# Longer runs of turned probabilities, and the turned context kept in device memory, in an eight-stage attention network on one core

## The chip, the cores and the metric

The kernel runs on one core of one Trainium2 chip. The metric is the device time of one execution in microseconds, as the median of several runs.

## The reference, cut to what matters

Four blocks follow each other on x (16 batches, 128 tokens, 256 wide) with a context ctx (16, 128, 192). Block 0 and block 3 are self attention, cross attention and a gated feed-forward; block 1 is a cross attention with eight heads of 256; block 2 is one cross attention. All is float32.

```
def attention(x, ctx, Wq, Wk, Wv, Wo, bo):       # 16 heads of 64
    q = (x @ Wq).reshape(b, n, HEADS, D_HEAD)
    k = (ctx @ Wk).reshape(b, m, HEADS, D_HEAD)
    v = (ctx @ Wv).reshape(b, m, HEADS, D_HEAD)
    sim = jnp.einsum('bihd,bjhd->bhij', q, k) * SCALE
    attn = jax.nn.softmax(sim, axis=-1)
    out = jnp.einsum('bhij,bjhd->bihd', attn, v).reshape(b, n, HEADS * D_HEAD)
    return out @ Wo + bo
...
h = layernorm(x, ln1_g, ln1_b);  x = attention(h, h, a1_...) + x          # self
h = layernorm(x, ln2_g, ln2_b);  x = attention(h, context, a2_...) + x    # cross
h = layernorm(x, ln3_g, ln3_b);  u, gate = jnp.split(h @ ff_Wp + ff_bp, 2, axis=-1)
x = u * jax.nn.gelu(gate, approximate=False) @ ff_Wo + ff_bo + x          # feed-forward
```

The context is the same in every block. What a cross stage needs of it is its transpose, since TensorE contracts over partitions.

## The kernel before, in words

The network is eight stages, numbered 0 to 7: `KIND = [SELF, CROSS, FF, L1, CROSS, SELF, CROSS, FF]`. L1 is the eight-head block. Each stage goes over eight groups of two batches; a body is the work on one group, and body (4,3) is group 3 of stage 4. Bodies 1 to 5 of a stage are a hardware loop; body 0, the last but one (left = 1) and the last (left = 0) are written out. There is no planner: every engine has its own hand-written order, and semaphores tie them together.

Products at full precision are made of three fast ones: each operand is split into a rounded high part and a rest (`hTh` and `hTl` of the normalised x, `cTh` and `cTl` of the context, `WAh` and `WAl` of the weights). Turns (transposes through TensorE against `ident`), scores and `weigh` take plain float32.

A body of a self or cross stage does the attention of its own group and, interleaved with it, the projections of the next group, twelve pieces: pieces 0 to 7 make Q (even) and K (odd), 8 to 11 make V. For a cross group K and V come from `cTh` and `cTl`. In TensorE's order (`attention`, line 1489 on) a body is: turns of the probabilities of quads 0 and 1 (a quad is four 128x128 tiles, four instructions), piece 0, turn 2, piece 1, turn 3, pieces 2 and 3, `weigh(0)`, `weigh(1)`, scores of the second half, pieces 4 and 5, then pieces 6 to 9 with one turn behind each, `weigh(2)`, `weigh(3)`, scores of the next group's first half, pieces 10 and 11, and a tail. The tail (`tail_order`) merges the heads with the output weights (M0 and M1, one per batch, 24 matmuls each) and turns what the group after next needs: X0 and X1, the normalised x of two batches, and for a cross group C0 and C1, its context. So (4,1) turns the context of group 3, (5,7) that of group 1 of stage 6, and the last L1 body that of (4,0); the opening of stage 4 turns that of (4,1).

The pieces and the turns of X and C share two PSUM banks, psG0 and psG1, as a ring; `g_drained[k]` counts how often bank k was emptied. ScalarE and VectorE empty them.

A quad's path before its turn: scores in psS, maxima on VectorE (L991), four exponentials on ScalarE (L619), a reciprocal on VectorE (`reciprocals`, L1000), the scaling on GpSimd (`normalise`, L530), the turn on TensorE (L1434), a copy to `PA` on VectorE (L1005). In a tail the exponentials of the next group's quads 2 and 3 come behind X0 and X1 on ScalarE, the reciprocals of quads 0 and 1 behind X0 and those of 2 and 3 behind X1 on VectorE.

The context comes raw from device memory into `cRaw` on SP's queue (L465, L466), is turned on TensorE (L1408), copied to `cTh` on ScalarE (L603), and `cTl` is made on VectorE (L971). There is one `cTh` and one `cTl`. The L1 stage has tiles of its own for the context and leaves those two alone. SP's queue carries also the weights of the next stage, issued behind body 0.

## Time and profile before

| | |
|---|---|
| median of 3 runs | 2013.77 us (2012.14, 2013.77, 2017.98) |
| profiled execution, its own time | 2012.0 us |
| span of the profile | 2010.2 us |
| busy: TensorE, VectorE, ScalarE, GpSimd | 98%, 68%, 55%, 28% |
| TensorE's share of the chain that ended last | 91% |
| DMA | 50.99 MB, 25 GB/s over the span |

The span runs from the first to the last instruction of the profiled execution; the time of the execution is a little longer. A busy TensorE is not TensorE at its peak, since matmuls overlap: what a matmul takes from the path is the distance to the start of the next.

### The profile page before, as it was taken

Reading aid. Unit: us, or ns where it says so; the run is one execution under the profiler, and the core shown is the slowest. Engines: PE = TensorE matmul, PEld = TensorE weight load, DVE = VectorE, ACT = ScalarE, POOL = GpSimd, SP = SyncE. Lnnn points to the kernel's source line nnn. Section 1 sums busy time; section 2 is a strip of 40 time slices with the busy share of each in tenths; the row PEclk is TensorE's granted clock in tenths of the full one; section 3 lists DMA queues with packets and bytes.
Section 4 is the critical chain, followed back from the end, with each engine's and each line's share of the span. In section 5 each row is a group of like instructions: output and inputs, shape, how many; then the busy total and the mean of one; then the engine's idle time right before and its main releaser. Section 6 shows DMA issues by size and latency. Waiting matters only on the chain.

```text
span 2010.2 us, 49269 instructions
## 1 busy us (share of the span) xinstructions
PE 1966.9 (98%) x17632; PEld 1828.2 (91%) x17632; DVE 1357.8 (68%) x3701; ACT 1113.4 (55%) x4054; POOL 562.8 (28%) x552
## 2 busy tenths in 40 slices
PE   7999999999989999999989999999999999998999
PEld 6999999999989988888879999999999999998999
DVE  6776677777676643444478777776666777777765
ACT  5555566565554434545356656665555666566443
POOL 1222232222333311101012222422222322224333
PEclk9999999999999999999999999999999999999999
DMA  4300002000040030000002000002000020000000
GB/s 150 90 0 0 0 7 69 12 5 10 1 149 25 1 85 12 6 10 5 6 12 96 6 10 5 2 22 70 0 0 0 7 75 6 10 5 2 12 16 16
DMA packets 37268, 50.99 MB, mean 25 GB/s; under 512 B 10401, under 2 KB 31905, under 8 KB 35745
## 3 DMA queue, kind: packets, MB, share of 16 engines
q1 hardware_dynamic: 36722, 48.25, 8.0%
q8 instruction: 72, 1.18, 0.2%
q10 hardware_dynamic: 432, 1.21, 0.2%
q14 instruction: 42, 0.34, 0.1%
HBM read 47.36 MB, written 2.10 MB: 25 GB/s over the span
## 4 chain that ended last, share of the span: by engine, by line
PE 91%; DVE 4%; ACT 3%; issue 1%; POOL 1%; DMA 0%; DVEq 0%; SPq 0%
PE psG L1388 12%; PE psG L1390 11%; PE psG L1389 11%; PE psS L1434 7%; PE psS L1483 7%; PE psO L1518 7%; PE psO L1388 5%; PE psO L1390 5%; PE psO L1389 5%; PE psS L1390 3%; PE psS L1389 3%; PE psS L1388 3%; PE psO L1679 1%; ACT Pr L619 1%; PE psS L1658 1%; PE psS L1654 1%
## 5 line engine op out<-in xcount | busy, mean ns | idle before, releaser
L530 POOL TENSOR_TENSOR Pr<-Pr,rsum 128x512 f32<-128x512 f32 x352 | 374.0, 1076 | 1243.1 <-DVE rsum L1000 1241.0
L619 ACT ACTIVATE Pr<-psS,negmax 128x128 f32<-128x128 f32 x1408 | 496.8, 395 | 109.2 <-DVE negmax L991 109.2
L1388 PE MATMUL psG<-hTh,WAh 128*128 128x256 f32 x1088 | 324.5, 298 | 7.7 <-DVE hTl L959 5.9
L619 ACT ACTIVATION_READ_ACCUMULATOR Pr<-psS,negmax 128x1 f32 x1408 | 331.7, 236 | 0.0
L1390 PE MATMUL psG<-hTh,WAl 128*128 128x256 f32 x1088 | 308.6, 284 | 0.0
L1389 PE MATMUL psG<-hTl,WAh 128*128 128x256 f32 x1088 | 308.3, 283 | 0.0
L991 DVE TENSOR_REDUCE negmax<-psS 128x4 f32<-128x512 f32 x352 | 223.4, 682 | 108.0 <-PE psS L1483 85.0
L1388 PE MATMUL psO<-WBh,Oh 128*128 128x256 f32 x864 | 251.4, 291 | 0.0
L1005 DVE COPY big<-psS 128x512 f32<-128x512 f32 x320 | 215.4, 685 | 46.9 <-PE psS L1434 44.7
L1390 PE MATMUL psO<-WBh,Ol 128*128 128x256 f32 x864 | 244.4, 283 | 0.0
L1389 PE MATMUL psO<-WBl,Oh 128*128 128x256 f32 x864 | 244.2, 283 | 0.0
L1388 PEld LDWEIGHTS psG<-hTh,WAh 128*128 128x128 f32 x1088 | 208.7, 192 | 14.6 <-DVE hTl L959 6.5
L1434 PE MATMUL psS<-ident,Pr 128*128 128x128 f32 x1408 | 205.8, 274 | 9.3 <-POOL Pr L530 9.3
L1389 PEld LDWEIGHTS psG<-hTl,WAh 128*128 128x128 f32 x1088 | 209.1, 192 | 0.0
L1390 PEld LDWEIGHTS psG<-hTh,WAl 128*128 128x128 f32 x1088 | 208.6, 192 | 0.0
L1434 PEld LDWEIGHTS psS<-ident,Pr 128*128 128x128 f32 x1408 | 162.8, 140 | 31.3 <-POOL Pr L530 11.9
L1483 PE MATMUL psS<-big 64*128 64x128 f32 x2560 | 164.4, 278 | 1.8 <-DVE big L1005 1.8
L1389 PEld LDWEIGHTS psO<-WBl,Oh 128*128 128x128 f32 x864 | 165.6, 192 | 0.1
L1388 PEld LDWEIGHTS psO<-WBh,Oh 128*128 128x128 f32 x864 | 165.3, 191 | 0.2
L1390 PEld LDWEIGHTS psO<-WBh,Ol 128*128 128x128 f32 x864 | 165.2, 191 | 0.0
L1483 PEld LDWEIGHTS psS<-big 64*128 64x128 f32 x2560 | 149.1, 188 | 15.6 <-issue 13.0
L1518 PE MATMUL psO<-big 128*64 128x128 f32 x2560 | 159.7, 277 | 1.6 <-DVE big L1005 1.6
(179 smaller groups left out, 4446.7 us busy)
## 6 DMA issues: line engine op xcount, KB each, us to landing
cRaw<-in_ctx SPq DMA_DIRECT2D x32, 192.0 KB, 2.4
raw<-in_L_xattn_Wq SPq DMA_DIRECT2D x3, 1024.0 KB, 5.1
raw<-in_L_xattn_Wo SPq DMA_DIRECT2D x3, 1024.0 KB, 12.2
raw<-in_L_xattn_a_Wq SPq DMA_DIRECT2D x2, 1024.0 KB, 5.6
raw<-in_L_xattn_a_Wo SPq DMA_DIRECT2D x2, 1024.0 KB, 14.3
cRaw<-in_ctx SPq DMA_DIRECT2D x32, 64.0 KB, 2.2
raw<-in_L_xattn_ff_Wp SPq DMA_DIRECT2D x1, 2048.0 KB, 7.7
raw<-in_L_xattn_Wq SPq DMA_DIRECT2D x1, 2048.0 KB, 7.4
```

The source lines that it names most:

```text
L530: pool.tensor_tensor(p4, p4, rsum[:, i % 4, :].unsqueeze(2).to_broadcast([P, 4, P]), ALU.mult).then_inc(p_ready, 1)
L619: ins = act.activation(Pr[:, i % 4, h * P:(h + 1) * P], scores[:, h * P:(h + 1) * P], ACT.Exp, bias=negmax[:, i % 4, h:h + 1], accum_out=e ...
L991: dve.reduce_max(negmax[:, i % 4, :], scores, AX_X, negate=True).then_inc(max_ready, 1)
L1005: dve.tensor_copy(PA[:, i % 4, :], psS[i % 4][:, :]).then_inc(pt_ready, 1)
L1388: pe.matmul(ps, lh, rh, start=start, stop=False)
L1389: pe.matmul(ps, lh, rl, start=False, stop=False)
L1390: return pe.matmul(ps, ll, rh, start=False, stop=stop)
L1434: ins = pe.transpose(ps[:, h * P:(h + 1) * P], Pr[:, i % 4, h * P:(h + 1) * P], ident[:, :])
L1483: ins = pe.matmul(psS[2 * (j % 2) + e][:, at:at + P], Q[rows, 2 * j + p, tok], K[rows, 2 * j + p, tok], start=True, stop=True)
L1518: ins = pe.matmul(psO[j % 2][e * HD:(e + 1) * HD, at:at + P], V[:, b, h * HD:(h + 1) * HD], PA[:, 2 * (j % 2) + e, at:at + P], start=True, ...
L1654: pe.matmul(ps[:, p * GT:(p + 1) * GT], TT[:, H1 + 2 * j + p, tok], cB[:, b, :, :].rearrange("p e n -> p (e n)"), start=False, stop=False, ...
L1658: ins = pe.matmul(ps[:, h * P:(h + 1) * P], TT[:, 4 * j + h, tok], cA[:, tok], start=False, stop=True, skip_group_check=True)
```

## The change

TensorE's order: the turns of quads 0 to 3 stand in one run of sixteen ahead of pieces 0 to 3, and in the second half pieces 4 to 7 run on, then turns 4 and 5, piece 8, turns 6 and 7, piece 9. VectorE's order follows: `low_o` of the second output comes ahead of the copy of quad 4, and the reciprocals of the next group's quads 0 to 3 come at four places instead of two.

The context: stage 1 turns it as before, and at the end of each body that did so SP stores `cTh` and `cTl` (256 KB each) to device memory (`keep_context`). Stages 4 and 6 no longer turn it; SP reads both tiles back (`fetch_context`) once the last piece that used the old ones is through, and TensorE waits for them ahead of piece 1.

```diff
+def turned(ph):
+    return KIND[ph] == CROSS and CROSS not in KIND[:ph]
+def reloaded(ph):
+    return KIND[ph] == CROSS and not turned(ph)
...
-    return ["X0", "M0", "X1", "C0", "M1", "C1"] if KIND[nxt[0]] == CROSS else ["X0", "M0", "X1", "M1"]
+    return ["X0", "M0", "X1", "C0", "M1", "C1"] if turned(nxt[0]) else ["X0", "M0", "X1", "M1"]
...
+            def keep_context(g):
+                sp.dma_start(kept_hi[bass.ds(g, 1), :, :, :].rearrange("g p c n -> p (g c) n"), cTh[:, :, :].bitcast(F32)).then_inc(context_kept, 16)
+                sp.dma_start(kept_lo[bass.ds(g, 1), :, :, :].rearrange("g p c n -> p (g c) n"), cTl[:, :, :].bitcast(F32)).then_inc(context_kept, 16)
+            def fetch_context(g):
+                sp.wait_ge(context_kept, 32 * GROUPS)
+                sp.dma_start(cTh[:, :, :].bitcast(F32), kept_hi[bass.ds(g, 1), :, :, :].rearrange("g p c n -> p (g c) n")).then_inc(context_back, 16)
+                sp.dma_start(cTl[:, :, :].bitcast(F32), kept_lo[bass.ds(g, 1), :, :, :].rearrange("g p c n -> p (g c) n")).then_inc(context_back, 16)
...
-                elif nxt and KIND[nxt[0]] == CROSS:
+                elif nxt and turned(nxt[0]):
                     load_context(*nxt)
+                    for k in (0, 1):
+                        sp.wait_ge(g_drained[k], halves_before(ph, g) + body_uses(ph, left) // 2)
+                    keep_context(nxt[1])
+                elif nxt and reloaded(nxt[0]):
+                    sp.wait_ge(g_full, uses_before(ph, g) + 12 * bool(projected(ph, g, left)))
+                    fetch_context(nxt[1])
...
                 if attends(ph) and ph and not attends(ph - 1):
-                    load_context(ph, 1)
+                    sp.wait_ge(g_full, G_BASE[ph])
+                    fetch_context(1)
...
+                    if not opens(g):
+                        act.wait_ge(context_kept, 32 * g)
...
-                    drain_turned(ph, g, 4)
+                    low_o(ph, g, 1)
                     reciprocals(ph, g, 7)
-                    low_o(ph, g, 1)
                     if opens(g):
                         low_b(ph, 0)
+                    drain_turned(ph, g, 4)
...
                     drain_v(proj[0], 1, ub + 10)
+                    reciprocals(*proj, 0)
                     score_maxima(*proj, 2)
                     score_maxima(*proj, 3)
+                    reciprocals(*proj, 1)
...
                     if use in ("X0", "X1") and proj:
-                        for i in range(2):
-                            reciprocals(*proj, 2 * b + i)
+                        reciprocals(*proj, 2 + b)
...
                 def piece(k):
+                    if k == 1 and reloaded(proj[0]):
+                        pe.wait_ge(context_back, 32 * (reloads_before(*proj) + 1))
...
-                turn_probabilities(ph, g, 0)
-                turn_probabilities(ph, g, 1)
-                if ph == 0 and opens(g):
-                    turn_probabilities(ph, g, 2)
-                    turn_probabilities(ph, g, 3)
+                for i in range(4):
+                    turn_probabilities(ph, g, i)
                 if opens(g) and opening_uses(ph):
                     pe.wait_ge(second_split, 2 * (ph > 0) + 2)
-                pe.wait_ge(g_drained[1], hb - (KIND[proj[0]] == CROSS))
-                piece(0)
-                if not (ph == 0 and opens(g)):
-                    turn_probabilities(ph, g, 2)
-                piece(1)
-                if not (ph == 0 and opens(g)):
-                    turn_probabilities(ph, g, 3)
-                piece(2)
-                piece(3)
+                pe.wait_ge(g_drained[1], hb - turned(proj[0]))
+                for k in range(4):
+                    piece(k)
                 weigh(0)
                 weigh(1)
                 scores(ph, g, 1)
-                piece(4)
-                piece(5)
-                for i in range(4, 8):
-                    piece(i + 2)
-                    turn_probabilities(ph, g, i)
+                for k in range(4, 8):
+                    piece(k)
+                turn_probabilities(ph, g, 4)
+                turn_probabilities(ph, g, 5)
+                piece(8)
+                turn_probabilities(ph, g, 6)
+                turn_probabilities(ph, g, 7)
+                piece(9)
                 weigh(2)
                 weigh(3)
```

## Rows read from the trace of the kernel before

**Rows 1.** The page's chain that ended last, its shares by engine.
```profile
PE 91%; DVE 4%; ACT 3%; issue 1%; POOL 1%; DMA 0%; DVEq 0%; SPq 0%
```

**Rows 2.** Windows: length, busy us of each engine (count), granted clock, DMA.
```profile
13.00:17.00 4.00, 3.89 (x18) 3.90 (x19) 2.95 (x5) 2.60 (x3) 0.00 (x0) 1.00 1.05 395
550.00:553.40 3.40, 3.40 (x31) 3.19 (x29) 2.08 (x5) 0.15 (x1) 2.31 (x2) 1.00 0.00 0
...
1092.55:1226.50 133.95, 133.95 (x1298) 125.90 (x1297) 98.39 (x261) 80.03 (x324) 37.83 (x37) 1.00 0.04 10
```

**Rows 3.** Timeline of TensorE (start, us), the tail of body (4,2).
```profile
1155.22 0.38 PE L1400 MATMUL psG<-ident,Z 128*128 128x128 f32 x2
1155.44 0.38 PE L1408 MATMUL psG<-ident,cRaw 128*128 128x128 f32 x2
```

**Rows 4.** Timeline of TensorE, the start of body (4,3).
```profile
1158.76 1.04 PE L1434 MATMUL psS<-ident,Pr 128*128 128x128 f32 x8
...
1160.82 0.28 PE L1389 MATMUL psG<-hTl,WAh 128*128 128x256 f32 x1
1160.94 0.29 PE L1390 MATMUL psG<-hTh,WAl 128*128 128x256 f32 x1
1161.07 0.60 PE L1434 MATMUL psS<-ident,Pr 128*128 128x128 f32 x4
1161.42 0.36 PE L1388 MATMUL psG<-cTh,WAh 128*128 128x256 f32 x1
1161.62 0.28 PE L1389 MATMUL psG<-cTl,WAh 128*128 128x256 f32 x1
```

**Rows 5.** Instructions on cRaw: count, duration ns (lowest, median, highest), starts.
```profile
L1408 PE MATMUL psG<-ident,cRaw x128: 270/273/328, 280.4 to 1809.2; 128*128 128x128 f32 x128
```

**Rows 6.** Timeline of TensorE, body (1,7).
```profile
551.09 1.91 PE L1434 MATMUL psS<-ident,Pr 128*128 128x128 f32 x16
```

**Rows 7.** Timeline of TensorE, body (4,3), both halves.
```profile
1165.64 0.28 PE L1449 MATMUL psG<-cTl,WAh 128*128 128x256 f32 x1
1165.85 1.97 PE L1518 MATMUL psO<-big 128*64 128x128 f32 x32
...
1176.89 0.39 PE L1466 MATMUL psG<-WAh,cTl 128*128 128x512 f32 x1
1177.12 0.60 PE L1434 MATMUL psS<-ident,Pr 128*128 128x128 f32 x4
```

**Rows 8.** Timeline of GpSimd; the releaser and its idle time in brackets.
```profile
1057.87 1.04 POOL L530 TENSOR_TENSOR Pr<-Pr,rsum 128x512 f32<-128x512 f32 x1 [0.57 <-DVE rsum L1000]
...
1157.84 2.04 POOL L530 TENSOR_TENSOR Pr<-Pr,rsum 128x512 f32<-128x512 f32 x2 [0.51 <-DVE rsum L1000]
...
1173.52 3.17 POOL L530 TENSOR_TENSOR Pr<-Pr,rsum 128x512 f32<-128x512 f32 x3 [0.16 <-DVE rsum L1000]
...
1294.21 3.02 POOL L530 TENSOR_TENSOR Pr<-Pr,rsum 128x512 f32<-128x512 f32 x2 [0.45 <-DVE rsum L1000]
...
1574.54 3.02 POOL L530 TENSOR_TENSOR Pr<-Pr,rsum 128x512 f32<-128x512 f32 x2 [0.45 <-DVE rsum L1000]
```

**Rows 9.** Timeline of VectorE, reciprocals 2 and 3 of body (4,3).
```profile
1157.59 0.46 DVE L1000 RECIPROCAL rsum<-esum 128x4 f32<-128x4 f32 x2
```

**Rows 10.** Timeline of TensorE at the borders of stages.
```profile
1036.42 0.35 PE L1388 MATMUL psG<-hTh,WAh 128*128 128x256 f32 x1 [0.44 <-DVE cTl L971]
...
1058.53 0.35 PE L1388 MATMUL psG<-hTh,WAh 128*128 128x256 f32 x1 [0.78 <-DVE cTl L971]
...
1298.28 0.36 PE L1388 MATMUL psG<-hTh,WAh 128*128 128x256 f32 x1
...
1571.06 0.41 PE L1408 MATMUL psG<-ident,cRaw 128*128 128x128 f32 x2 [0.74 <-DVE hTl L959]
...
1579.01 0.36 PE L1388 MATMUL psG<-hTh,WAh 128*128 128x256 f32 x1
```

**Rows 11.** DMA issues: tile, queue, count, size each, median us to landing.
```profile
out_x<-X SPq DMA_DIRECT2D x8, 256.0 KB, 2.2
```

More of the change, by code:

```diff
@@ L84 @@
 O_USES = [{SELF: 4, CROSS: 4, FF: 0, L1: 4}[k] for k in KIND]
-PREP_USES = {SELF: 2, CROSS: 4, FF: 2, L1: 2}
+PREP_USES = [4 if k == CROSS and CROSS not in KIND[:n] else 2 for n, k in enumerate(KIND)]
 A_CHUNKS = [{SELF: 6, CROSS: 6, FF: 4, L1: 0}[k] for k in KIND]
 B_CHUNKS = [{SELF: 2, CROSS: 2, FF: 2, L1: 0}[k] for k in KIND]
+def turned(ph):
+    return KIND[ph] == CROSS and CROSS not in KIND[:ph]
+def reloaded(ph):
+    return KIND[ph] == CROSS and not turned(ph)
 def before(counts, ph):
@@ L134, in prep_uses @@
 def prep_uses(group):
-    return PREP_USES[KIND[group[0]]] if group else 0
+    return PREP_USES[group[0]] if group else 0
 def l1_order(left):
     if left == 0:
-        return ["M0", "X0", "X1", "M1", "C0", "C1"]
+        return ["M0", "X0", "X1", "M1"]
     order = ["T0", "T1", "T2", "M0", "T3", "C0", "T4", "M1", "C1", "T5"]
@@ L169, in context_uses @@
 def context_uses(ph):
-    return 2 * (KIND[ph] == CROSS)
+    return 2 * turned(ph)
 def opening_uses(ph):
     if attends(ph) and not (ph and attends(ph - 1)):
-        return 12 + context_uses(ph) + (PREP_USES[KIND[ph]] if ph == 0 else 0)
+        return 12 + context_uses(ph) + (PREP_USES[ph] if ph == 0 else 0)
     return 10 if KIND[ph] == L1 else 0
@@ L218, in context_preps_before, with reloads_before @@
     return GROUPS * sum(k in (CROSS, L1) for k in KIND[:ph]) + g
+def reloads_before(ph, g):
+    return GROUPS * sum(reloaded(p) for p in range(ph)) + g
 def norms_before(ph, g):
@@ L316, in build @@
         stored = sem("stored")
+        context_kept, context_back = sem("context_kept"), sem("context_back")
         ident_ready = sem("ident_ready")
@@ L462, in load_context @@
                     sp.wait_ge(c_turned, 2 * n)
-                if ph == L1PH + 1 and opens(g):
-                    sp.wait_ge(cu_copied, GROUPS)
                 sp.dma_start(cRaw[:, :, 0:DC], src).then_inc(context_loaded, 16)
                 sp.dma_start(cRaw[:, :, DC:2 * P], src[:, :, P:DC]).then_inc(context_loaded, 16)
+            def keep_context(g):
[5 more added lines that the diff above has]
+                sp.dma_start(cTl[:, :, :].bitcast(F32), kept_lo[bass.ds(g, 1), :, :, :].rearrange("g p c n -> p (g c) n")).then_inc(context_back, 16)
             def body(ph, g, left):
@@ L609, in turn_x, with turn_c @@
                     turn_x_batch(ph, b, first[0] + b, (first[1] + b) % 2)
-            def turn_c(ph, first):
+            def turn_c(ph, g, first):
                 for b in range(2):
-                    turn_c_batch(ph, b, first[0] + b, (first[1] + b) % 2)
+                    turn_c_batch(ph, g, b, first[0] + b, (first[1] + b) % 2)
             def exps(ph, g, i, scores):
@@ L740, in attention @@
                     if use[0] in "XC":
-                        turn = turn_x_batch if use[0] == "X" else turn_c_batch
-                        turn(nxt[0], int(use[1]), ub + p0 + k, k % 2)
+                        if use[0] == "X":
+                            turn_x_batch(nxt[0], int(use[1]), ub + p0 + k, k % 2)
+                        else:
+                            turn_c_batch(*nxt, int(use[1]), ub + p0 + k, k % 2)
                     if proj and use in ("X0", "X1"):
@@ L1155, in attention @@
                     drain_v(proj[0], 1, ub + 10)
+                    reciprocals(*proj, 0)
                     score_maxima(*proj, 2)
                     score_maxima(*proj, 3)
+                    reciprocals(*proj, 1)
                     if not nxt:
-                        for i in range(3):
-                            reciprocals(*proj, i)
+                        reciprocals(*proj, 2)
                 order = tail_order(nxt if proj else None)
@@ L1280, in reassociated @@
                     score_maxima(ph, g + 1, 0)
-                else:
-                    turn_c(*nxt, (ub + at("C0"), 0))
                 if left >= 2:
@@ L1733, in reassociated @@
                     turn_c_batch(ph, g + 1, 1, at("C1"), free)
-                else:
-                    turn_c(*nxt, at("C0"), free)
                 if left:
@@ L1837, in _ @@
                     for k in range(7):
+                        if k == 4 and reloaded(ph):
+                            pe.wait_ge(context_back, 32 * (reloads_before(ph, 0) + 1))
                         project(ph, k % 4, k, free, k >= 4)
@@ L1846, in _ @@
                         values(ph, k % 2, (k - 8) // 2, k, free)
-                    if KIND[ph] == CROSS:
-                        turn_c(ph, 1, 12, free)
-                    else:
+                    if KIND[ph] != CROSS:
                         turn_second(ph)
```

13 lines of the change are left out of this document (6 added, 7 removed).

## The prediction

> **What bounds the kernel now.** I read the page's chain first, then windows of single stretches, then TensorE's instructions in order of time, and last the engines around them. The chain that ended last is 91% TensorE [rows 1]. The windows say it more sharply: over four whole cross bodies, 133.95 us, TensorE is busy for 133.95 us, and the granted clock is 1.00 [rows 2]. So a steady body costs what TensorE's instructions cost from start to start, and the other engines count only at stage borders. The reader is to see that the duration of one matmul (0.27 us for a turn, [rows 5]) is a latency with overlap; I price by the distance between starts.
>
> **Context turns removed.** In the tail of a steady cross body two turns of Z start at 1155.22 and two of cRaw at 1155.44 [rows 3]: 0.22 for two. A run of eight turns spans 1.04 us, of which 0.27 is the last one's latency, so 0.77 / 7 = 0.11 each [rows 4]; the run of sixteen spans 1.91, and 1.64 / 15 = 0.109 [rows 6]. A turned group needs four turns of cRaw, 0.436 us. Stages 4 and 6 lose them in all sixteen groups, 64 of the 128 instructions [rows 5]. Twelve groups are made in steady bodies (4,0) to (4,5) and (6,0) to (6,5): 12 x 0.436 = **-5.2 us**. One is made in (5,7): **-0.4**. The other three stand at waits and are priced below. The copies of ScalarE and VectorE that go with them lie beside TensorE, which never waits in those windows.
>
> **Turns in runs.** This part looks large: seven runs in a body become three, in 38 bodies. Does the edge of a run cost anything? From the last matmul before a run of four (1160.94) to the second matmul behind it (1161.62) are 0.68 us; less two pitches of 0.12 that is 0.44, again 0.11 for each turn [rows 4]. The second matmul behind a run comes late (0.20 behind the first), but the first comes early, 0.03 behind the last turn, and the two cancel. So **0** for the merging. One edge is new: values (512 columns) straight into `weigh`. A 256-column matmul is followed by `weigh` after 0.21, its pitch of 0.12 and 0.09 more; the 512-column pitch is 0.23 [rows 7], so I take 0.32, which the edge that goes balances. The bounds are 0.23 (nothing more) and 0.44 (both rows added): -3.4 to +4.6 us over 38 bodies.
>
> **Do the moved turns now wait?** Turn 2 was 2.31 us behind turn 0 (1158.76, 1161.07, [rows 4]) and will be 0.87 behind it, turn 3 will be 1.31 behind. GpSimd scales quads 2 and 3 as a pair, 1157.84 to 1159.88 [rows 8]. But reciprocal 2 moves up to X0, and quad 2 with it. Reciprocals 2 and 3 end at 1158.05 together, and only the third waits for its exponentials there [rows 9]; one scaling of 1.02 behind that ends at 1159.1. With cRaw's turns gone turn 0 comes at 1158.32 and turn 3 at 1159.63. Slack 0.5 us: **0**. If that cover were gone, each 0.1 us of wait would come up in 24 bodies (six each of stages 0, 4, 5 and 6), 2.4 us. In the second half pieces 4 to 7 run on, then turns 4 and 5, piece 8, turns 6 and 7: turn 6 keeps its place, 1177.12 [rows 7], turn 7 follows at 1177.56, and quads 5 to 7 are scaled by 1176.69 [rows 8]: **0**.
>
> **The body behind the last but one.** Ahead of it VectorE has a weight chunk between X0 and X1, and GpSimd's scaling takes 1.51 instead of 1.02 beside it: a pair from 1294.21 in (4,7) takes 3.02 [rows 8]. Quad 3 is then scaled by about 1295.8; pieces start 0.36 behind turn 3 at 1296.2, pieces 0 and 1 take 1.52 and 1.44, and piece 2 starts at 1299.2 against 1298.28, less 0.08 for the longer second pitch [rows 10]. **+0.8 us**: turn 3 used to stand behind two pieces, which hid this. In (5,6) cRaw's turns stood at waits for VectorE, 0.90 us at the first (its row names 0.74 of it) and 0.26 at the second, so removing them frees 0.44 + 1.16 = 1.6 us. But quad 3 is scaled from 1574.54 + 0.05 on, by 1576.1 [rows 8], so piece 2 starts at 1576.1 + 0.36 + 1.52 + 1.2 = 1579.2, and it did start at 1579.01 [rows 10]: the stall goes to turn 3, **+0.1**. In (0,6), whose context is still turned, reciprocal 2 waits some 0.15 us for its exponentials and pushes X1: **+0.2**.
>
> **Opening of stage 4.** The last L1 body ends with two batches of context at 1034.79 and 1035.54, and the projection starts behind a wait for cTl at 1036.42 [rows 10]. Now piece 0 can start at 1034.79: its operands are ready, its bank is drained. 1.63 and 0.07 for the pitch: **-1.7 us**. Behind the opening four more turns go, and a second wait for cTl, up to 1058.53 [rows 10]; but quad 3 is scaled from 1057.87 to 1058.91 [rows 8], so turn 3 starts at 1058.95 and piece 0 at 1059.3, with both moved turns behind it instead of ahead. Counting 0.87 for them, the old order stood at 1059.4: **-0.1**.
>
> **The transfers.** `fetch_context` waits for piece 11, which ends one merge (24 matmuls, 3.0 us) ahead of 1155.22, near 1152.1. It has until piece 1 of the next body, near 1161.5: 9.4 us. A store of 256 KB lands in 2.2 us [rows 11]; for two I take 4.4 us. Not on the path. In the opening the same two have 5.4 us. SP now sits in waits ahead of the weights of the next stage, up to one body, and those are needed five bodies on. ScalarE's new wait for `context_kept` ends 30 us before it comes to it. **0** for all.
>
> **Sum.** -5.2 - 0.4 - 1.7 - 0.1 + 0.8 + 0.1 + 0.2 = **-6.3 us** from the profiled execution's 2012.0: 2005.7. That execution lies 1.8 us under the median of the runs shown, 2013.77, and those spread over 5.8 us; I forecast for the middle of the two, 2012.9: **2006.6 us**, 0.31% less.
>
> **Rivals.**
> *Scaling comes late (slower).* If GpSimd's pair took 3.02 us in every body, from 1157.84 to 1160.86, turn 3 would wait 1.23 us in 24 bodies, +30 us: 2036. For it: it takes 1.51 each in three bodies. Against it: VectorE has no weight chunk in the other tails. It decides from 0.26 us of wait in each of the 24 (6.3 / 24).
> *The same, but mild (no change).* Reciprocal 2 moves but its scaling still ends with the pair at 1159.88, 0.25 behind turn 3's place, +6.0 us: 2012.6.
> *Runs do pay (faster).* If an edge cost the 0.08 that its second pitch shows, four edges in 38 bodies would give -12 us: 1994.5. Against it: runs of four, eight and sixteen all give 0.11 for each turn.
> *The reload is late (slower).* It decides above 9.4 us, more than four times the 2.2 of one store; at 12 us piece 1 would wait nearly 3 us in 14 bodies, +40 us: 2047. Against it: nothing else is on the queue there.
> *The clock.* From 13 to 17 us, behind an idle TensorE, 18 matmuls take 3.89 us, 0.22 each against 0.12 later [rows 2, 4]; that is the pitch of the lower of the two levels, though the column reads 1.00. If a run of sixteen did this to the four pieces behind it (5.4 us), it would cost 4 us in 38 bodies: near 2160. The window with sixteen turns and four more in it reads 1.00 [rows 2]. The Trainium skill, "TensorE: Matmul & The Clock Gate", Part 4, says of turns on TensorE that the full clock does not engage for them, since they do not count as activity in the same way; by that rule this rival would be the forecast, and the window speaks against it.
>
> **How the numbers follow.** Forecast 0.62; runs pay, or the new edge is cheap, 0.11; mild form 0.12; scaling late 0.07; reload late 0.04; clock 0.01; other costs 0.03. A measurement of this kernel can tell 0.3%, 6.0 us, from no change, and my sum stands on that line: of the 0.62 I put 0.34 beyond it and 0.28 within. Faster 0.34 + 0.11 = 0.45; same 0.28 + 0.12 = 0.40; slower 0.15. The forecast's own range is 2004 to 2009. With the bounds of the new edge and the mild form it is 2001.5 to 2013.5, which leaves out the stronger half of "runs pay" and the slower cases.
>
> **What would show it.** Turns of cRaw 64 instead of 128. Steady cross bodies of stages 4 and 6 33.06 us instead of 33.50, all other steady bodies unchanged. From the last matmul ahead of a run of sixteen to the second behind it 1.98 us. Turn 3 of (4,7) and (5,7) waiting for GpSimd 1.3 to 1.9 us. No wait for a DMA at piece 1. I am wrong if a steady self body changes its length, if `weigh` starts much off 0.32 behind the values, or if turn 3 waits in steady bodies.

## The result and the profile after

The changed kernel took 2007.31 us (median of 6 runs, 2004.54 to 2010.56). The kernel before, run beside it, took 2017.49 (median of 6, 2012.14 to 2019.19). The ratio on record is 0.9963, with a 95% interval of 0.9952 to 0.9973 (it is not the quotient of these two medians, which is 0.9950): 0.37% faster, where 0.31% and 2006.6 us were forecast. The profiled execution of after took 2006.94 us, its span is 2004.8 against 2010.2. All times "from turn 0" below are starts of the first turn of a body's probabilities; (4,7) is group 7 of stage 4.

Windows of after (length, busy us of each engine with counts, granted clock, DMA): four whole cross bodies, then the first body of stage 0, then three short stretches.

```profile
1124.02:1255.90 131.88, 131.88 (x1283) 124.06 (x1281) 94.95 (x252) 77.25 (x316) 38.31 (x37) 1.00 0.05 16
34.87:74.06 39.19, 36.84 (x334) 34.24 (x333) 28.52 (x71) 23.75 (x90) 11.06 (x11) 0.96 0.29 84
41.00:44.40 3.40, 3.40 (x18) 3.40 (x18) 3.09 (x18) 2.15 (x4) 0.00 (x0) 0.54 0.00 0
563.20:566.60 3.40, 3.28 (x17) 2.99 (x16) 1.65 (x4) 2.04 (x12) 1.34 (x2) 0.53 0.02 5
1846.60:1850.00 3.40, 3.37 (x18) 3.07 (x17) 1.65 (x4) 2.14 (x13) 1.31 (x2) 0.53 0.00 0
```

TensorE still never waits in a steady body, and four bodies take 131.88 us where [rows 2] have 133.95 for four. The last three rows have no counterpart in the clock column of before: 17 or 18 matmuls in 3.40 us, a granted clock near its lower level, 1.2 of 2.4 GHz. They are one reason why single executions differ, and they come back below.

The page's chain, the page's row of the turns, the row of cRaw's turns, and two page rows of the DMA issues (KB each, us to landing):

```profile
PE 93%; DVE 3%; ACT 2%; issue 1%; POOL 1%; DMA 0%; SPq 0%; DVEq 0%; POOLq 0%
...
L1468 PE MATMUL psS<-ident,Pr 128*128 128x128 f32 x1408 | 183.6, 275 | 11.4 <-POOL Pr L565 11.3
...
cTh<-kept_hi SPq DMA_DIRECT2D x16, 256.0 KB, 2.7
cTl<-kept_lo SPq DMA_DIRECT2D x16, 256.0 KB, 3.0
```
```profile
L1442 PE MATMUL psG<-ident,cRaw x64: 270/272/328, 281.8 to 1004.7; 128*128 128x128 f32 x64
```

The chain answers to [rows 1] and the count of 64 to the 128 of [rows 5]. Now the timeline of TensorE, the tail of body (4,2) and the start of (4,3), beside [rows 3, 4], and then its second half beside [rows 7]:

```profile
1153.91 0.38 PE L1434 MATMUL psG<-ident,Z 128*128 128x128 f32 x2
1154.04 0.36 PE L1422 MATMUL psO<-WBh,Oh 128*128 128x256 f32 x1
...
1156.88 0.28 PE L1424 MATMUL psO<-WBh,Ol 128*128 128x256 f32 x1
1157.00 1.91 PE L1468 MATMUL psS<-ident,Pr 128*128 128x128 f32 x16
1158.66 0.36 PE L1422 MATMUL psG<-hTh,WAh 128*128 128x256 f32 x1
1158.87 0.28 PE L1423 MATMUL psG<-hTl,WAh 128*128 128x256 f32 x1
1158.98 0.28 PE L1424 MATMUL psG<-hTh,WAl 128*128 128x256 f32 x1
...
1160.17 0.28 PE L1422 MATMUL psG<-cTh,WAh 128*128 128x256 f32 x1
...
1175.39 1.03 PE L1468 MATMUL psS<-ident,Pr 128*128 128x128 f32 x8
...
1177.18 0.39 PE L1500 MATMUL psG<-WAh,cTl 128*128 128x512 f32 x1
1177.50 1.97 PE L1554 MATMUL psO<-big 128*64 128x128 f32 x32
```

From 1156.88 to 1158.87 are 1.99 us, where 1.98 was forecast for a run of sixteen. From the last value matmul to the weighing are 0.32, as taken (316 to 319 ns where the next group is a cross group, 326 or 327 where it is a self group). GpSimd and VectorE beside [rows 8, 9], in the same body: the scalings of quads 0 to 3, and reciprocal 3.

```profile
1150.73 1.04 POOL L565 TENSOR_TENSOR Pr<-Pr,rsum 128x512 f32<-128x512 f32 x1 [8.74 <-DVE rsum L1037]
1151.99 1.04 POOL L565 TENSOR_TENSOR Pr<-Pr,rsum 128x512 f32<-128x512 f32 x1 [0.22 <-DVE rsum L1037]
1154.31 1.04 POOL L565 TENSOR_TENSOR Pr<-Pr,rsum 128x512 f32<-128x512 f32 x1 [1.28 <-DVE rsum L1037]
1156.82 1.04 POOL L565 TENSOR_TENSOR Pr<-Pr,rsum 128x512 f32<-128x512 f32 x1 [1.47 <-DVE rsum L1037]
```
```profile
1156.56 0.18 DVE L1037 RECIPROCAL rsum<-esum 128x4 f32<-128x4 f32 x1 [0.21 <-ACT Pr L656]
```

Quad 3 is scaled at 1157.86, turn 3 starts at 1157.00 + 1.31: 0.45 us of slack, where 0.5 was forecast. The body behind the last but one, (4,7), beside [rows 10]:

```profile
1289.73 1.47 PE L1468 MATMUL psS<-ident,Pr 128*128 128x128 f32 x12
1292.54 0.65 PE L1468 MATMUL psS<-ident,Pr 128*128 128x128 f32 x4 [1.34 <-POOL Pr L565]
1292.95 0.36 PE L1422 MATMUL psG<-hTh,WAh 128*128 128x256 f32 x1
```

Turn 3 comes 2.81 behind turn 0 instead of 1.31: a wait of 1.50. (5,7) shows the same, 2.82. One body earlier, in the tail of (4,6), the first turn of Z waits for VectorE, and ScalarE's queue ahead of it is:

```profile
1283.48 0.44 PE L1434 MATMUL psG<-ident,Z 128*128 128x128 f32 x2 [0.64 <-DVE big L1077]
```
```profile
1276.51 0.60 ACT L686 ACTIVATE big<-psG 128x512 f32<-128x512 f32 x1 [3.45 <-PE psG L1500]
1277.00 1.99 ACT L607 ACTIVATE WAh<-raw 128x1024 fp32r<-128x1024 f32 x2
1278.89 0.59 ACT L663 ACTIVATE Oh<-psO 128x512 fp32r<-128x512 f32 x1
```

In before the same turn waited 0.21:

```profile
1286.41 0.44 PE L1400 MATMUL psG<-ident,Z 128*128 128x128 f32 x2 [0.21 <-DVE big L1040]
```

**The whole span, from turn 0 to turn 0, in the two profiled executions:**

| stretch | before | after | difference | forecast |
|---|---|---|---|---|
| start to (0,0) | 35.13 | 34.87 | -0.26 | 0 |
| (0,0) to (0,1) | 37.69 | 39.19 | +1.50 | 0 |
| (0,1) to (0,6), five self bodies | 174.68 | 174.44 | -0.24 | 0 |
| (0,6) to (1,0) | 70.09 | 70.86 | +0.77 | +0.2 |
| (1,0) to (1,7), turned cross bodies | 233.50 | 233.17 | -0.33 | 0 |
| (1,7) to (4,1), with stages 2, 3 | 540.67 | 538.51 | -2.16 | -2.2 |
| (4,1) to (4,6), five cross bodies | 167.49 | 164.86 | -2.63 | -2.2 |
| (4,6) to (5,0) | 69.36 | 70.26 | +0.90 | +0.8 |
| (5,0) to (5,6), six self bodies | 209.55 | 209.32 | -0.23 | 0 |
| (5,6) to (6,0) | 70.12 | 70.05 | -0.07 | -0.3 |
| (6,0) to (6,7) | 233.54 | 230.51 | -3.03 | -2.6 |
| (6,7) to the end | 168.38 | 168.76 | +0.38 | 0 |
| sum | 2010.2 | 2004.8 | -5.4 | -6.3 |

### The profile page after: what moved, and what is told of

Same layout as the page of the kernel before. It is cut to its first block, busy times and chain, and to the rows that moved or that the text cites. A ratio compares the mean times of both kernels' runs of the same rounds, so it can differ in the third digit from the quotient of the medians.

```text
span 2004.8 us, 49042 instructions
## 1 busy us (share of the span) xinstructions
PE 1960.9 (98%) x17568; PEld 1822.6 (91%) x17568; DVE 1343.0 (67%) x3669; ACT 1101.9 (55%) x4022; POOL 568.9 (28%) x552
## 4 chain that ended last, share of the span: by engine, by line
PE 93%; DVE 3%; ACT 2%; issue 1%; POOL 1%; DMA 0%; SPq 0%; DVEq 0%; POOLq 0%
PE psG L1422 12%; PE psG L1424 11%; PE psG L1423 11%; PE psS L1468 8%; PE psS L1517 7%; PE psO L1554 7%; PE psO L1422 5%; PE psO L1424 5%; PE psO L1423 5%; PE psS L1424 3%; PE psS L1423 3%; PE psS L1422 3%; PE psO L1709 1%; PE psS L1688 1%; PE psG L1434 1%; PE psS L1684 1%
## 5 line engine op out<-in xcount | busy, mean ns | idle before, releaser
L1422 PE MATMUL psG<-hTh,WAh 128*128 128x256 f32 x1088 | 319.3, 293 | 7.2 <-DVE hTl L996 6.8
L1042 DVE COPY big<-psS 128x512 f32<-128x512 f32 x320 | 208.9, 684 | 21.5 <-PE psS L1468 17.2
L1468 PE MATMUL psS<-ident,Pr 128*128 128x128 f32 x1408 | 183.6, 275 | 11.4 <-POOL Pr L565 11.3
L1468 PEld LDWEIGHTS psS<-ident,Pr 128*128 128x128 f32 x1408 | 158.0, 141 | 30.0 <-POOL Pr L565 15.4
L1046 DVE TENSOR_TENSOR Ol<-psO,Oh 128x512 fp32r<-128x512 f32 x160 | 108.9, 682 | 83.8 <-ACT Oh L663 83.8
```

The source lines that it names most:

```text
L1042: dve.tensor_copy(PA[:, i % 4, :], psS[i % 4][:, :]).then_inc(pt_ready, 1)
L1046: dve.tensor_tensor(o_parts(Ol, o), psO[o % 2][:, :].rearrange("p (b n) -> p b n", b=2), o_parts(Oh, o).bitcast(F32), ALU.subtract).then_i ...
L1422: pe.matmul(ps, lh, rh, start=start, stop=False)
L1468: ins = pe.transpose(ps[:, h * P:(h + 1) * P], Pr[:, i % 4, h * P:(h + 1) * P], ident[:, :])
```

## The experiments

Twelve kernels ran. The first four shared 15 runs of the kernel before (median 2014.72), the next four one run (2015.9), then three shared 11 (2012.62), and the last had one (2014.85).

**1. The cache alone.** TensorE's order, VectorE's copies and the reciprocals are those of before; the context stays in device memory.

```diff
-                for i in range(4):
-                    turn_probabilities(ph, g, i)
...
+                turn_probabilities(ph, g, 0)
+                turn_probabilities(ph, g, 1)
...
+                piece(0)
+                turn_probabilities(ph, g, 2)
+                piece(1)
+                turn_probabilities(ph, g, 3)
```

> The changed kernel with only its cache: the context is kept and reloaded, while TensorE's turns of probabilities, the copies behind them and the reciprocals stand at their old places. My theory (what TensorE's instructions and waits around cRaw cost is the whole gain, and the runs pay little): 13 groups x 0.436 us, 1.7 us at the opening of stage 4, and some 0.7 of the 1.6 us of waits in (5,6), so 8 us less than the kernel before, about as fast as the changed kernel or 1 us faster; steady self bodies 34.94 us, steady cross bodies of stage 4 33.06. Rival (the runs are what pays): at most 4 us less than before.

Measured: 2006.92 us (5 runs, 2005.35 to 2007.49), ratio 0.996 (0.9947 to 0.9974), as good as the whole change and 8 us less than before, as its theory had it. Steady cross bodies of stages 4 and 6 33.07, self bodies 34.92, (4,6) to (5,0) 69.36 and (5,6) to (6,0) 69.07.

**2. The runs alone.** The kernel before with the new order on TensorE, VectorE's new copies and reciprocals; the context is turned for every group.

```diff
+                for i in range(4):
+                    turn_probabilities(ph, g, i)
...
+                for k in range(4):
+                    piece(k)
```

> The kernel before with only the new order of the turns of probabilities, of the copies behind them and of the reciprocals; the context is turned in every cross stage as before. My theory: +0.8 us in (4,7), +0.2 each in (0,7) and (5,7), and, as the changed kernel's trace has it, 0.05 us less in a steady self body and 0.08 less in a steady cross body, so within 2 us of the kernel before. Rival (the edges of runs cost 0.08 each): 12 us less.

Measured: 2014.95 us (11 runs), ratio 1.0002 (0.9993 to 1.0011). The rival in which runs pay 12 us falls. The runs are not inert, though: (4,6) to (5,0) takes 70.29 instead of 69.36 and (0,6) to (0,7) 37.15 instead of 36.54, while steady bodies are shorter (self 34.89 instead of 34.94, cross 33.41 instead of 33.50). What they win in the bodies they lose at the ends of stages.

**3. Reciprocals in pairs again.** The kernel after; reciprocals 0 to 3 return to their old places.

```diff
                     drain_v(proj[0], 1, ub + 10)
-                    reciprocals(*proj, 0)
                     score_maxima(*proj, 2)
                     score_maxima(*proj, 3)
-                    reciprocals(*proj, 1)
...
-                        reciprocals(*proj, 2 + b)
+                        for i in range(2):
+                            reciprocals(*proj, 2 * b + i)
```

> The changed kernel with the reciprocals of the next group's quads in pairs again (0 and 1 behind X0, 2 and 3 behind X1). My theory: quad 3 is then scaled 1.55 us behind turn 0, as in the kernel before, and its turn stands at 1.31, so turn 3 waits for GpSimd some 0.3 us in the steady bodies whose tail has no turn of cRaw (24), 7 us more than the changed kernel. Rival (another thing covers it, the place of reciprocal 2 does not matter): no wait, same time.

Measured: 2025.82 us (3 runs, 2022.48 to 2026.14), ratio 1.0052 (1.0035 to 1.0069): slower than before. The timeline of TensorE in body (5,2) shows why; the run of sixteen lasted 1.91 in after:

```profile
1403.95 2.27 PE L1468 MATMUL psS<-ident,Pr 128*128 128x128 f32 x16
```

Turn 3 starts at 1.61 instead of 1.31. Steady bodies are 0.35 to 0.37 longer, 7.9 us from (0,1) to (0,6), (4,1) to (4,6), (5,0) to (5,6) and (6,1) to (6,6). The pairs of bodies at the ends of stages 4 and 5 lose 2.2 and 4.8 more, and (0,7) 1.6. The wait was expected; that the ends of stages would add as much as the steady bodies was not. The inconspicuous move of three reciprocals (0 and 1 ahead of the tail, 2 behind X0) carries the run of sixteen.

**4. The weight chunk ahead of the tail.** The kernel after; in the last body but one VectorE makes its chunk ahead of X0, not between X0 and X1.

```diff
+                if proj and left == 1 and attends(ph + 1):
+                    dve.wait_ge(wa_split, wa_due(ph + 1, 2))
+                    low_chunk(ph + 1, 2)
                 order = tail_order(nxt if proj else None)
...
-                    if use == "M0" and left == 1 and attends(ph + 1):
-                        dve.wait_ge(wa_split, wa_due(ph + 1, 2))
-                        low_chunk(ph + 1, 2)
```

> The changed kernel with VectorE's rounding of weight chunk 2 in the last body but one moved ahead of X0, where VectorE waited 1.8 us for ScalarE, instead of between X0 and X1. My theory (the chunk makes X1, reciprocal 3 and turn 3 late): turn 3 of (4,7) and (5,7) waits no more (1.5 us each), the waits in the tail of (0,6) go (about 1 us), so 4 us less than the changed kernel. Rival (the chunk then delays X0 and its bank, and the wait only moves): no gain.

Measured: 2005.97 us (5 runs, 2001.12 to 2007.69), ratio 0.995 (0.9933 to 0.9968). TensorE in (4,7):

```profile
1292.17 1.47 PE L1468 MATMUL psS<-ident,Pr 128*128 128x128 f32 x12
1293.82 0.66 PE L1468 MATMUL psS<-ident,Pr 128*128 128x128 f32 x4 [0.18 <-POOL Pr L565]
```

Turn 3 at 1.65 instead of 2.81; (4,6) to (5,0) 69.10, (5,6) to (6,0) 68.76, (0,6) to (0,7) 36.72. Together 2.9 us less than after, where about 4 was expected. The totals alone do not part it from after, since the two intervals overlap.

**5 and 6. One half of the body at a time.** The kernel after with the second half in the old order, and with the first half in the old order.

```diff
-                for k in range(4, 8):
-                    piece(k)
-                turn_probabilities(ph, g, 4)
-                turn_probabilities(ph, g, 5)
-                piece(8)
...
+                piece(4)
+                piece(5)
+                for i in range(4, 8):
+                    piece(i + 2)
+                    turn_probabilities(ph, g, i)
```

> The kernel after with the second half of a body in the old order (pieces 4 and 5, then each of turns 4 to 7 behind a piece of its own; VectorE's copies there in their old order too); the first half keeps its run of sixteen. The bodies of the kernel after are shorter than merging at no price allows: a self body 34.89 us against 34.94, a reloaded cross body 32.97 against the forecast 33.06. Theory A, the gain lies at the edge between values and the weighing, where the second half changed: here it is gone, self bodies 34.94 and cross bodies of stages 4 and 6 33.06 to 33.07. Theory B, each edge that goes pays the same: the first half lost two edges of the four, so half of it stays, self 34.91 to 34.92 and cross 33.02. Total within 3 us of the kernel after under either.

> The kernel after with the first half of a body in the old order (turns 2 and 3 behind pieces 0 and 1); the second half keeps its two runs of eight. Theory A (the gain lies in the second half): self bodies 34.89, cross bodies of stages 4 and 6 32.97 as in the kernel after. Theory B (each edge pays the same): 34.92 and 33.02. Under both the stall of turn 3 in the last bodies of stages 4 and 5 goes back to where it was hidden behind two pieces: from turn 0 of body (4,6) to that of (5,0) 69.3 to 69.5 us instead of 70.26, from (0,6) to (0,7) 36.5 to 36.7 instead of 37.14, together -1.4 us.

Measured: one run each, 2011.14 and 2005.79 us. Body lengths from the traces, with the time from the start of the last weighing to what follows it:

| kernel | self | cross, stages 4 and 6 | last weighing |
|---|---|---|---|
| before | 34.94 | 33.50 | 1.955 |
| 1, cache alone | 34.92 | 33.07 | 1.953 |
| 5, run of sixteen alone | 34.94 | 33.08 | 1.953 |
| 6, runs of eight alone | 34.87 | 32.97 | 1.898 |
| after | 34.89 | 32.97 | 1.897 |
| 12, turn 7 ahead (below) | 34.92 | 33.00 | 1.898 |

Theory A holds: all of the gain lies in the second half. In the first half, from turn 0 to the first weighing, a self body takes 7.58 before and 7.59 after: merging two edges there gives nothing. The other half of the expectation failed: with the old first half (4,6) to (5,0) still took 69.93, not 69.3 to 69.5, and (0,6) to (0,7) 37.11. Run 8 looks into that.

**7. The reload behind the second turn of Z.** The kernel after; SP's wait ahead of `fetch_context` asks for all uses of the ring in the body.

```diff
-                    sp.wait_ge(g_full, uses_before(ph, g) + 12 * bool(projected(ph, g, left)))
+                    sp.wait_ge(g_full, uses_before(ph, g) + body_uses(ph, left))
```

> The kernel after with the reload of the turned context issued behind the second merge of a body instead of behind piece 11, about 6.4 us later; everything else as it was. In the kernel after the two transfers are issued 6.4 us ahead of turn 0 of the next body, the second lands 3.0 us behind its issue, and piece 1, which needs them, starts 2.63 us behind turn 0: 5.6 us to spare. My theory, only the arrival at piece 1 counts: issued 0.2 us behind turn 0 they land at 3.6, piece 1 waits 1.0 us (0.7 to 1.3) in each of the 14 bodies with a reload, cross bodies of stages 4 and 6 33.9 to 34.1 instead of 32.97, total +14 us, 2021. Rival, the reload has more room than that or something else covers it: no change, 2007. Rival, a transfer that lands among the context pieces slows TensorE itself: more than +20 us, with a longer pitch of the matmuls in the pieces behind it.

Measured: 2006.45 us, bodies as in after. This did not test what it was meant to: merges do not use that ring in these bodies, so the wait ended at the second turn of Z. SP's timeline in body (4,2), whose successor's turn 0 is at 1155.79:

```profile
1153.26 0.33 SPq L493 DMA_DIRECT2D cTh<-kept_hi  x1
1153.68 0.38 SPq L494 DMA_DIRECT2D cTl<-kept_lo  x1
```

The delay was 3.3 us, not 6.4, and the expectation had also put piece 1 2.63 us behind turn 0 where the trace of after has 3.17. It shows that 3.3 us of delay cost nothing.

**8. The old first half in the last body of a stage alone.**

```diff
+                if left == 0:
+                    turn_probabilities(ph, g, 0)
+                    turn_probabilities(ph, g, 1)
...
+                    piece(0)
+                    turn_probabilities(ph, g, 2)
+                    piece(1)
+                    turn_probabilities(ph, g, 3)
...
```

> The kernel after with the first half of the last body of each attention stage alone in the old order (turns 2 and 3 behind pieces 0 and 1). My theory, as the prediction had it: turn 3 of these bodies waits for GpSimd because it lost the two pieces ahead of it. So here the wait shrinks from 1.5 us to 0 to 0.3 in (4,7) and (5,7), and from turn 0 of (4,6) to that of (5,0) are 69.3 to 69.5 us instead of 70.26, from (5,6) to (6,0) 68.9 to 69.2 instead of 70.05; total about 2 us less than the kernel after, 2005. Rival, the late scaling holds the body back wherever turn 3 stands (by turn 1 or by weigh behind the pieces): both stretches stay within 0.2 us of the kernel after. All steady bodies as after: 34.89 and 32.97.

Measured: 2011.37 us, one run at a granted clock of 0.995; (4,6) to (5,0) 69.93 and (5,6) to (6,0) 69.72, against 70.26 and 70.05 in after. The stall shrinks by 0.33, not by 0.9. TensorE in (4,7):

```profile
1292.61 1.03 PE L1468 MATMUL psS<-ident,Pr 128*128 128x128 f32 x8
1294.21 0.39 PE L1422 MATMUL psG<-hTh,WAh 128*128 128x256 f32 x1 [0.56 <-DVE hTl L996]
1295.75 0.60 PE L1468 MATMUL psS<-ident,Pr 128*128 128x128 f32 x4
1296.50 0.39 PE L1422 MATMUL psG<-hTh,WAh 128*128 128x256 f32 x1 [0.15 <-DVE WAl L1369]
```

Piece 0 waits for VectorE's `hTl` (it starts 0.84 behind the last turn's start, where 0.03 is usual) and piece 1 for its weight chunk. Turn 3 was hidden behind two pieces, but these were themselves held back by VectorE, which is late as a whole. So theory and rival both missed: the place of turn 3 is a third of the difference between after and before, and run 4 shows that the lateness itself is worth more.

**9. The reload behind turn 0 of the next body.**

```diff
-                    sp.wait_ge(g_full, uses_before(ph, g) + 12 * bool(projected(ph, g, left)))
+                    if attends(ph):
+                        sp.wait_ge(t_full, quads_before(ph, g) + QUADS[ph] + 1)
...
```

> The run before this one on the reload delayed it by 3.3 us only (it was released at the second turn of Z, 2.5 us ahead of turn 0; the second transfer landed 0.9 behind turn 0, 1.8 ahead of piece 1) and changed nothing, so the arrival at piece 1 was never late. Here the reload is issued behind turn 0 of the next body, about 0.6 us behind its start. My theory, only the arrival at piece 1 counts: the two transfers land 0.6 + 0.5 + 2.9 = 4.0 us behind turn 0, piece 1 is wanted at 2.63, so it waits 1.4 us (1.1 to 1.9) in each of 14 bodies; cross bodies of stages 4 and 6 34.2 to 34.8 us instead of 32.97, total 2007 + 20 = 2027 (2022 to 2034). Rival, something else covers it (the pieces behind take up the delay): total within 4 us of the kernel after. All self bodies and stage 1 unchanged, 34.89 and 33.41.

Measured: 2021.5 us. TensorE and SP in body (4,3), whose lines stand three lower in this kernel:

```profile
1160.80 1.91 PE L1471 MATMUL psS<-ident,Pr 128*128 128x128 f32 x16
...
1163.86 0.28 PE L1427 MATMUL psG<-hTh,WAl 128*128 128x256 f32 x1
1164.85 0.39 PE L1425 MATMUL psG<-cTh,WAh 128*128 128x256 f32 x1 [0.71 <-DMA cTl<-kept_lo]
1165.07 0.28 PE L1426 MATMUL psG<-cTl,WAh 128*128 128x256 f32 x1
```
```profile
1161.58 0.33 SPq L493 DMA_DIRECT2D cTh<-kept_hi  x1
1162.00 0.38 SPq L494 DMA_DIRECT2D cTl<-kept_lo  x1
```

Issued 0.78 behind turn 0, landed at 4.05, wanted at 3.17: piece 1 waits 0.87 us, in (4,1) 2.2. 13 bodies wait so (the expectation said 14) and are 0.9 to 1.1 us longer, (4,1) 2.3, and the total is 14 us above after, not 20; the piece's place read wrongly is most of the difference. Only the arrival at piece 1 counts, and in after it has 5.6 us to spare (issued 1151.59, 3.0 to landing, piece 1 at 1160.17).

**10 and 11. The parts that the runs speak for.** Run 11 is run 4 once more. Run 10 adds to it the old first half in every body, and keeps the two runs of eight.

```diff
-                for i in range(4):
-                    turn_probabilities(ph, g, i)
+                turn_probabilities(ph, g, 0)
+                turn_probabilities(ph, g, 1)
...
+                piece(0)
+                turn_probabilities(ph, g, 2)
+                piece(1)
+                turn_probabilities(ph, g, 3)
```

> Three parts that the runs so far speak for, together: the cached context; the second half in two runs of eight with the first half in its old order (steady bodies 34.87 and 32.97 us, the shortest seen); VectorE's weight chunk of the last body but one moved ahead of the tail. Theory: in (4,7) and (5,7) with the old first half it was VectorE's low part of the normalised activations that held piece 0 back by 0.77 us and its chunk that held piece 1 back by 0.35; with the chunk moved both waits go. From turn 0 of (4,6) to that of (5,0) 68.6 to 69.0 us (69.10 with the chunk moved alone, 69.93 with the order alone), from (5,6) to (6,0) 68.3 to 68.7. Total 0.5 to 1.5 us less than with the chunk moved alone: 2004 to 2005.5 median, fastest run 2000 to 2001, ratio to the kernel before 0.9935 to 0.9955. Rival, the wait moves on to GpSimd's scaling of quad 3 and nothing is added: the two stretches as with the chunk moved alone, 69.1 and 68.8, ratio 0.995 to 0.996.

> The kernel after with VectorE's weight chunk moved ahead, once more, on the same chip as the run that adds the old first half to it. Ratio to the kernel before 0.994 to 0.996 as in its first run (0.995). Against the kernel after (0.9963) it is a gain of 2.9 us by the two stretches, so 0.9949 is what the stretches give; if the stretches do not add up to the total, 0.9963.

Measured: run 10 2000.7 us (5 runs, 1999.69 to 2005.71), ratio 0.9933 (0.992 to 0.9947), the fastest kernel here and faster than after, whose interval begins at 0.9952. (4,6) to (5,0) 68.79, (5,6) to (6,0) 68.45, both as its theory had them, and the median lower than the 2004 to 2005.5 it named. Run 11 2003.16 (6 runs), ratio 0.9953 (0.9937 to 0.9968), with the two stretches again at 69.11 and 68.75. The interval alone does not part 0.9949 from 0.9963. Single executions at a granted clock of 1.00 do: 2004.54 for after, 2001.12, 2001.33 and 2002.37 for runs 4 and 11, 1999.69 and 1999.89 for run 10, and 2011.27 to 2012.0 (6 executions) for before.

**12. Turn 7 ahead of piece 9.** Run 5 with one edit.

```diff
-                for i in range(4, 8):
+                for i in range(4, 7):
                     piece(i + 2)
                     turn_probabilities(ph, g, i)
+                turn_probabilities(ph, g, 7)
+                piece(9)
```

> The kernel of the run 'first half' (second half in the old order, self bodies 34.94 us, cross bodies of stages 4 and 6 33.08) with one edit: turn 7 goes ahead of piece 9 instead of behind it, right behind turn 6; turns 4 and 5 stay apart. In the trace of the kernel before the seventeenth matmul of the last weighing comes 149 ns behind its predecessor where the others come after 98 to 104: it needs VectorE's copy of turn 7, which ends 0.13 us ahead of it; in the kernel after piece 9 lies between, the copy ends 0.95 ahead, and the weighing is 57 ns shorter. Theory C, the 0.05 to 0.09 us that a body gains is this wait and the rest of the weighing behind it, not the price of an edge: this kernel, with only one edge less, has the bodies of the kernel after, self 34.87 to 34.89, cross 32.97 to 33.00, and its last weighing takes 1695 ns from first to last start instead of 1752. Theory B, each edge that goes pays alike (two were merged away in this half): half the gain, self 34.91, cross 33.02, and the weighing takes 1752. Total within 4 us of the kernel after.

Measured: 2008.65 us; the weighing is 1.898 in every body that was read, as theory C has it. The reloaded cross body falls from 33.08 to 33.00, three quarters of the way to after. The self body falls only from 34.94 to 34.92, where theory C had 34.87 to 34.89 and theory B 34.91, since the values behind the scores take 2.90 instead of 2.86 there. So the wait inside the weighing is shown; why the self body still lacks 0.03 us is not. TensorE and VectorE of before, where the last weighing stands right behind turn 7:

```profile
1178.72 0.60 PE L1434 MATMUL psS<-ident,Pr 128*128 128x128 f32 x4
1179.25 2.02 PE L1518 MATMUL psO<-big 128*64 128x128 f32 x32
```
```profile
1179.36 0.69 DVE L1005 COPY big<-psS 128x512 f32<-128x512 f32 x1 [0.75 <-PE psS L1434]
```

And VectorE of after, where piece 9 lies between and the weighing starts at 1177.50:

```profile
1176.19 1.28 DVE L1042 COPY big<-psS 128x512 f32<-128x512 f32 x2
```

In before the copy of turn 7 ends at 1180.05, and the seventeenth matmul of the weighing, the first that reads it, starts at 1180.18. Matmuls come in pairs here. The seventeenth opens its pair 109 ns behind its predecessor and the nineteenth, which opens the next, 149 ns, where the others come after 98 to 104 (the expectation has the 149 ns at the seventeenth). Otherwise so long a distance, 153 or 154 ns, stands only ahead of the third matmul of a weighing. In after the copy ends at 1177.47, 0.95 us before the seventeenth matmul.

The last weighing takes 1.954 to 1.956 in the 25 bodies of before that are in the hardware loops, 1.97, 2.20 and 2.00 in (1,0), (4,0) and (6,0), and 1.90 in the other ten of the 38. So the late copy is not all of it. In (4,6), which is written out, it comes as late, and nothing is lost:

```profile
1279.77 1.97 PE L1518 MATMUL psO<-big 128*64 128x128 f32 x32
```
```profile
1279.87 0.69 DVE L1005 COPY big<-psS 128x512 f32<-128x512 f32 x1 [0.75 <-PE psS L1434]
```

The trace has the weight load of the seventeenth matmul 73 ns ahead of it in (4,6), at 1280.617. In (4,3) it stands at 1180.175, 7 ns ahead, behind a register instruction of TensorE's queue at 1180.09 that (4,6) does not have. The loss of 0.05 us in a group of 32 matmuls seems to need both, the late copy and the wait as the loop makes it; no run took the two apart.

## Why the prediction was right, and where it was not

**Context turns, right.** 64 turns are gone, and the cache alone takes 0.42 to 0.43 us from a cross body (33.50 to 33.07), 0.436 forecast. It is the change's whole gain: runs 1 and 2 split it into 0.4% and nothing. From (1,7) to (6,7) the cache alone takes 8.7 us away (1290.7 to 1282.1), and the new order gives 0.9 of that back (1283.5 in after, 0.5 of it a low-clock stretch).

**Turns in runs: price of an edge right, one term missed.** Runs of sixteen give 1.64 us from first to last start, the new edge 0.319, and merging in the first half costs 0.01. But "the two cancel" was worked out for the edges alone. [Rows 7] even show the first weighing at 1.97 us; the second, 2.02, was not looked at. The wait for the copy of turn 7 in it is what goes, 0.056 us in a body. In a cross body another 0.03 to 0.04 goes in the pieces and values around it, and no run names the cause. The 25 bodies in the hardware loops are 0.05 (self) and 0.08 to 0.10 (cross) shorter in after than forecast, 1.8 us together. The prediction called itself wrong if a steady self body changed its length: by that sign this step was wrong, though its sum was not far off.

**Slack of turn 3, right.** 0.45 us measured, 0.5 forecast. Run 3 takes the cover away, and the kernel is slower than before: that is a wait of the mild rival's size, which the moved reciprocals kept off. Its price was set at 6.0 us; at a wait of 0.30 it was 7.9 in steady bodies and more than twice that in all.

**The body behind the last but one: size right, reasoning half wrong.** Forecast +0.8 in (4,7), measured +0.90 from (4,6) to (5,0); but (4,7) itself gives only 0.48 of it. I took 1.51 us for quad 3's scaling beside the chunk; as the only one left it took 1.04 and ended 2.75 behind turn 0, so pieces started 0.3 earlier than forecast. The explanation "turn 3 used to stand behind two pieces, which hid this" failed in run 8. In before TensorE already lost some 0.7 at turn 1 and 0.3 at piece 1 of this body, and the cause of all of these is VectorE's chunk between X0 and X1: with it moved, turn 3 comes at 1.65 in the new order (run 4), and in the old one (4,7) falls to 34.97 us from the 35.96 of before (run 10).

The other 0.43 lies in (4,6), and no step of the prediction had it. Piece 9 now stands behind turn 7, nearer to the weighing. ScalarE copies its values and then, in the last body but one of a stage, two weight chunks (1.99 us) ahead of `Oh`; so `Oh`, VectorE's `Ol`, its copy of piece 10 and with it the bank of the first turn of Z all come 0.4 later. The wait grows from 0.21 to 0.64. Run 5, with the second half in the old order, has 0.2 there, run 12 with only turn 7 moved has 0.6. It costs 0.34 in (0,6) and (5,6) too, 1.1 us in all: the change's second half gives and takes by the same edit. In (5,6) to (6,0) the stall of 1.6 did go to turn 3 as forecast, and this 0.34 is more than the way from -0.3 to -0.07. In (0,6) to (1,0) it is more than half of what came on top of +0.2.

**Opening of stage 4, right; behind it the missed term again.** From turn 0 of the last L1 body the first weighing of (4,0) comes 1.67 us earlier in after (50.75 against 52.42), where -1.7 and -0.1 were forecast. From (1,7) to (4,1) after took 538.51 with one of the low-clock stretches in it, run 11 took 537.99 without: -2.7 instead of -2.2. What is over lies in the second half of (4,0), where VectorE makes a weight chunk among its copies. TensorE and VectorE of before:

```profile
1078.56 2.27 PE L1518 MATMUL psO<-big 128*64 128x128 f32 x32
```
```profile
1075.58 1.71 DVE L1324 TENSOR_TENSOR WBl<-raw,WBh 128x1024 fp32r<-128x1024 f32 x1
...
1078.41 1.27 DVE L1005 COPY big<-psS 128x512 f32<-128x512 f32 x2
```

The copy of turn 7 ends at 1079.68, and the seventeenth matmul starts at 1079.73, 0.35 us behind its predecessor. The weighing takes 2.20 us, in after 1.90, and the pieces and turns ahead of it take 0.20 less in after. Neither was in the sum.

**Transfers, right.** They cost nothing in the span, with 5.6 us to spare (forecast 5.0: 9.4 less 4.4). Runs 7 and 9 bracket it: 3.3 us of delay are free, and arrival 0.9 past the need costs a body 0.9 to 1.1. Outside the span there is a cost that no step had: the profiled executions of kernels with the cache take 2.1 to 2.2 us more than their spans, those of before and run 2 take 1.8.

**The clock.** The window over four bodies with runs of sixteen reads 1.00, and behind the run in (4,3) the matmuls of 256 columns still start 0.12 us apart, so the runs did not lower it. The Trainium skill, "TensorE: Matmul & The Clock Gate", Part 4, has it that the full clock does not engage for turns, since they do not count as activity in the same way. By that the clock might have fallen behind sixteen turns, and this trace does not show it. The stretches at 0.53 and 0.54 in after's profile all lie elsewhere: in the first body of stage 0 and at the ends of (1,7) and (6,7), each behind a wait of TensorE of 1.84 to 1.95 us. The first accounts for the +1.50 from (0,0) to (0,1), since runs 6, 7 and 11 take 37.70 to 37.72 there with the same or nearly the same order. Nor are they a property of after: before's executions have a mean granted clock of 0.996 to 1.00 too. At 1.00 on both sides the difference is 2011.4 - 2004.5 = 6.9 us, closer to the forecast of 6.3 than the 5.4 of the two profiles, though after has only one such execution.

**How much of it was luck.** The mechanism of the gain was right. That the sum lies within 0.6 us is in part misses that offset each other: steady bodies gave 1.8 us more than forecast and (4,0) 0.5 more; the ends of stages gave 0.9 less, and 0.3 stands outside the span.

## What to carry to other kernels

Where TensorE never waits in the steady body, count instructions off its queue; their order is worth nothing in itself. An order pays or costs through what it puts between a producer on another engine and the matmul that reads it, so look inside long groups too: a wait of 50 ns in the middle of 32 matmuls hides in the mean. And before stacking the consumers of four quads in one run, spread their producers: here three reciprocals issued earlier made the difference between 0.4% faster and 0.5% slower.

## What the runs showed of the hardware

Executions of one kernel differ by up to 7 us. A part of that is short stretches, like the three in the rows of the first section, in which the granted clock is near half. In them matmuls of 256 columns start 0.21 us apart instead of 0.12, and one stretch costs 1.5 us in (0,0), 0.5 in (1,7) and 0.4 in (6,7). They appear now and then behind the same few waits of TensorE: in the first body of stage 0, where stages 1 and 6 end and where stage 4 begins (in run 3 also where stage 5 ends), and in the profiled execution of before at none of them. Before takes 2011.27 to 2012.0 us at a mean granted clock of 1.00 and 2014.17 us or more at 0.997 and below. Another part is the time from the start to (0,0), 34.05 to 37.25 us in the fourteen profiles. For a change worth 0.3% executions at a mean granted clock of 1.00 are the sharper comparison.
